# Where the second norm's weight and bias are applied: on stored rows by VectorE, or on transposed rows by ScalarE

**Trace summary.** The page is one execution under the profiler, slowest core; times in us unless marked ns, Lnnn a source line. Parts: engine busy times, 40 slices in busy tenths (PEclk is TensorE's granted clock), DMA queues, the critical chain, the costliest instruction groups (busy, mean ns, idle before and its releaser), DMA issues. The chain is left out here.

```text
span 2398.3 us, 47343 instructions
## 1 busy us (share of the span) xinstructions
PE 2246.4 (94%) x18025; PEld 1343.6 (56%) x18025; DVE 1878.7 (78%) x3723; ACT 1511.6 (63%) x3190; POOL 496.1 (21%) x405
## 2 busy tenths in 40 slices
PE   4995999999999999999999999999996787999997
PEld 2553545544545454455445454454444676999997
DVE  3552998998998989989999899899824796666664
ACT  2541387787787877877878778778772212545443
POOL 0001000120201201202001001011004304777765
PEclk9997699999999999999999999999987798999999
DMA  5997325254253352541533525515015454444541
GB/s 154 292 270 225 36 28 64 30 68 57 31 74 46 47 64 34 68 56 29 73 46 46 64 34 68 60 24 74 11 20 162 147 167 115 109 110 120 126 117 32
DMA packets 145221, 203.78 MB, mean 85 GB/s; under 512 B 61227, under 2 KB 108033, under 8 KB 136705
## 3 DMA queue, kind: packets, MB, share of 16 engines
q1 hardware_dynamic: 132736, 191.11, 40.6%
q0 software_dynamic: 12288, 10.05, 3.1%
HBM read 134.24 MB, written 71.83 MB: 86 GB/s over the span
## 5 line engine op out<-in xcount | busy, mean ns | idle before, releaser
L686 DVE TENSOR_REDUCE rowmax<-m_banks 128x1 f32<-128x512 f32 (+3 forms) x2560 | 1377.3, 602 | 135.3 <-PE m_banks L613 83.1
L654 ACT ACTIVATE probs<-s_banks 128x512 f32<-128x512 f32 (+3 forms) x2560 | 1182.3, 540 | 325.9 <-PE s_banks L601 162.7
L601 PE MATMUL s_banks<-qs,ks 50*128 50x512 f32 (+3 forms) x2560 | 852.7, 432 | 8.7 <-ACT probs L654 5.8
L613 PE MATMUL m_banks<-ks,qs 48*128 48x512 f32 (+3 forms) x2560 | 830.1, 432 | 28.9 <-PEq L88 21.7
L601 PEld LDWEIGHTS s_banks<-qs,ks 50*128 50x128 f32 x2560 | 409.7, 186 | 388.4 <-ACT probs L654 373.3
L634 PE MATMUL v_bank<-probs,vs 128*32 128x512 f32 (+3 forms) x5120 | 608.1, 547 | 0.3
L613 PEld LDWEIGHTS m_banks<-ks,qs 48*128 48x128 f32 x2560 | 422.4, 189 | 235.8 <-DVE rowmax L686 183.4
L547 POOL CAST nparts<-negmax 128x16 fp32r<-128x16 f32 x64 | 12.6, 196 | 1176.3 <-DVE negmax L692 1176.3
L1433 PE MATMUL e_banks<-w_parts,hid_parts 128*128 128x256 f32 x1536 | 192.3, 287 | 1.6 <-DVE hid_parts L1352 1.4
L573 PE MATMUL m_banks<-c_identb,c_later_row 64*128 64x64 bf16 x1024 | 192.6, 197 | 0.0
L573 PE MATMUL m_banks<-c_identb,c_later_row_swapped 64*128 64x64 bf16 x1024 | 192.3, 197 | 0.0
(11 more groups left out here) (186 smaller groups left out, 1871.4 us busy)
## 6 DMA issues: line engine op xcount, KB each, us to landing
w<-in_L_ffn_fc_w SPq DMA_DIRECT2D x32, 1024.0 KB
qs<-q_scratch SPq DMA_DIRECT2D x96, 256.0 KB, 8.3
ks<-k_scratch SPq DMA_DIRECT2D x96, 256.0 KB, 10.1
q_scratch<-parts SPq DMA_DIRECT2D x64, 256.0 KB, 4.3
k_scratch<-parts SPq DMA_DIRECT2D x64, 256.0 KB, 4.5
v_scratch<-vt SPq DMA_DIRECT2D x16, 512.0 KB, 7.7
v_in<-v_scratch SPq DMA_DIRECT2D x32, 256.0 KB, 11.1
qs<-mrows SPq DMA_DIRECT2D x512, 2.0 KB
```

The costliest lines, as they stand in the source:

```text
L601: ins = pe.matmul(bank, ks[rows, slot, h // 2, k * P:(k + 1) * P], qs[rows, slot, h // 2, q * CH + first:(q + 1) * CH], start=True, stop=n ...
L613: ins = pe.matmul(bank[:, 0:width], qs[rows, slot, h // 2, t * P:(t + 1) * P], ks[rows, slot, h // 2, c * CH:c * CH + width], start=True, ...
L654: act.activation(probs[:, n % PR, 0:width], s_banks[:, (NS * group + n) % SRING, 0:width], ACT.Exp, scale=SCALE).then_inc(p_ready, 1)
L686: dve.tensor_reduce(out, scores, AX.X, ALU.max).then_inc(m_used, 1)
```

**Timings so far.**

- time, median of 3 executions: 2394.55 us (2393.84 to 2403.82)
- profiled execution: span 2398.3 us; no time of its own apart from the span is on record
- busy TensorE matmul, VectorE, ScalarE, GpSimd: 2246.4, 1878.7, 1511.6, 496.1 us
- stage C's busy stretch: about 1826 to 1915 us of the span
- stage E: from about 2003 us to the end

**Reference program.**

```python
xn = layernorm(x)                                   # x: 2 x 2048 x 256, float32
x + attention(xn) + ffn(xn)

# ffn, from the second norm on (T = 4096 tokens, D = 256, E = 16 experts, C = 512 places each)
hidden = resid + (ctx @ o_w + o_b)
xt = layer_norm(hidden, ln2_w, ln2_b).reshape(T, D) # (h - mean) * rsqrt(var + eps) * ln2_w + ln2_b
logits = xt @ router_w                              # 16 experts, two chosen for each token
xin = einsum("tec,td->ecd", dispatch, xt)           # the rows of each expert
h = gelu(einsum("ecd,edf->ecf", xin, fc1_w) + fc1_b)
eout = (einsum("ecf,efd->ecd", h, fc2_w) + fc2_b) * 0.8
```

**Modification.** The two passes over the stored rows go, so that the rows in DRAM are normalized without weight and bias. Where these rows are transposed, the features lie on the partitions, and ScalarE's copy out of PSUM applies weight and bias as one column each: once for the router, and for each expert. The experts' low part needs the whole value beside the rounded high part, so ScalarE writes it to a new tile, `x_whole`, with a second activation, and VectorE subtracts from that tile where it read PSUM before. The weight and bias are loaded as columns where they were broadcast to all partitions. Two waits keep the order of buffers that the removed passes kept.

```diff
--- before.py
+++ after.py
@@ -853,6 +853,7 @@
                 dve.wait_ge(biased, c + 1)
                 if c >= 2:
                     dve.wait_ge(sums_ready, c - 1)
+                    dve.wait_ge(xt_ready, c - 1)
                 for half in range(2):
                     pair = slice(2 * half, 2 * half + 2)
                     dve.wait_ge(front_ready, c * FRONT + half + 1)
@@ -871,6 +872,8 @@
 
                 u, now = c % 2, xt_now[:, c % 2]
                 dve.wait_ge(std_ready, c + 1)
+                if c > 0:
+                    dve.wait_ge(xt_ready, c)
                 settle(dve.reciprocal(rstd[:, :], std[:, u, :]))
                 if c >= 2:
                     dve.wait_ge(xt_stored[u], 16 * (c // 2))
@@ -878,10 +881,7 @@
                 for j in range(TPC):
                     last = dve.tensor_scalar(now[:, j, :], hidden[:, u, j, :], meanvar[:, u, j, 0:1], rstd[:, j:j + 1],
                                              ALU.subtract, ALU.mult)
-                settle(last)
-                settle(dve.tensor_tensor(now, now, const["ln2w"][:, :].unsqueeze(1).to_broadcast([P, TPC, D]), ALU.mult))
-                dve.tensor_tensor(now, now, const["ln2b"][:, :].unsqueeze(1).to_broadcast([P, TPC, D]),
-                                  ALU.add).then_inc(xt_ready, 1)
+                last.then_inc(xt_ready, 1)
 
             dve.wait_ge(last_sums_in, 16 * GH)
             dve.reciprocal(rec[:, :], sums[:, :]).then_inc(last_rec_ready, 1)
@@ -899,14 +899,15 @@
 
             def back(c):
                 for k in range(BACK):
-                    src, out = banks[:, k, :], None
+                    src, out, how = banks[:, k, :], None, {}
                     if k < KD:
                         out = xtT[:, k, :]
+                        how = {"scale": const["ln2w"][:, k:k + 1], "bias": const["ln2b"][:, k:k + 1]}
                     else:
                         out = logits[:, c * TPC:(c + 1) * TPC, :]
                         src = src[:, 0:TPC * E].rearrange("p (j e) -> p j e", e=E)
                     act.wait_ge(back_ready, c * BACK + k + 1)
-                    act.activation(out, src, ACT.Copy).then_inc(back_out, 1)
+                    act.activation(out, src, ACT.Identity, **how).then_inc(back_out, 1)
 
             root(0)
             for c in range(NCH):
@@ -1236,6 +1237,7 @@
         w2_parts = sb("w2_parts", [P, 2, FB, D], F32R)
         scaled = sb("scaled", [P, 2, CAP // P, D])
         xinT = sb("xinT", [P, 2, KD, CAP], F32R)
+        x_whole = sb("x_whole", [P, KD, CAP])
         hid = sb("e_hid", [P, HRING, CAP])
         hid_parts = sb("hid_parts", [P, 2, FB, CAP], F32R)
         eout = sb("eout", [P, 2, CAP // P, D])
@@ -1334,7 +1336,7 @@
                 e = i * 2 + u
                 for h in range(KD):
                     dve.wait_ge(x_high, e * KD + (h + 1))
-                    dve.tensor_tensor(xinT[:, LO, h, :], banks[:, XBANK + h, :], f32(xinT[:, HI, h, :]),
+                    dve.tensor_tensor(xinT[:, LO, h, :], x_whole[:, h, :], f32(xinT[:, HI, h, :]),
                                       ALU.subtract).then_inc(x_split, 1)
                 if first:
                     return
@@ -1374,7 +1376,9 @@
             def rows(e):
                 for h in range(KD):
                     act.wait_ge(turned, e * KD + (h + 1))
-                    act.activation(xinT[:, HI, h, :], banks[:, XBANK + h, :], ACT.Copy).then_inc(x_high, 1)
+                    how = {"scale": const["ln2w"][:, h:h + 1], "bias": const["ln2b"][:, h:h + 1]}
+                    act.activation(xinT[:, HI, h, :], banks[:, XBANK + h, :], ACT.Identity, **how)
+                    act.activation(x_whole[:, h, :], banks[:, XBANK + h, :], ACT.Identity, **how).then_inc(x_high, 1)
 
             def expert(i, u, more):
                 e = i * 2 + u
@@ -1463,11 +1467,11 @@
         loads.append((const["wu"][DC:2 * DC, 2, :], w["W_uv"]))
         for name, key in (("qw", "q_w"), ("kw", "k_w"), ("vw", "v_w"), ("ow", "o_w"), ("Wo", "W_o"), ("rw", "router_w")):
             loads.append((const[name][:, :, :], w[key].rearrange(halves, p=P)))
-        for name, key in (("ln2w", "ln2_w"), ("ln2b", "ln2_b"), ("ob", "o_b")):
-            loads.append((const[name][:, :], w[key].rearrange("(a d) -> a d", a=1).to_broadcast([P, D])))
+        loads.append((const["ob"][:, :], w["o_b"].rearrange("(a d) -> a d", a=1).to_broadcast([P, D])))
         loads.append((b1_rows[:, :], w["fc1_b"].rearrange("e (f p) -> (e f) p", p=P)))
         columns = [(const[name][:, :], w[key].rearrange("(h p) -> p h", p=P))
-                   for name, key in (("ln1w", "ln1_w"), ("ln1b", "ln1_b"), ("qb", "q_b"), ("kb", "k_b"))]
+                   for name, key in (("ln1w", "ln1_w"), ("ln1b", "ln1_b"), ("qb", "q_b"), ("kb", "k_b"),
+                                     ("ln2w", "ln2_w"), ("ln2b", "ln2_b"))]
         v_bias = w["v_b"].rearrange("(g h d) -> h d g", h=GH, d=HD)
         columns += [(const["vb"][h * VW:h * VW + HD, :], v_bias[h]) for h in range(GH)]
         ALL = 16 * (len(loads) + len(columns))
@@ -1537,7 +1541,7 @@
     with ExitStack() as ctx:
         shapes = {"wd": [P, KD, 2 * DC], "wu": [P, 3, D], "qw": [P, KD, D], "kw": [P, KD, D], "vw": [P, KD, D],
                   "ow": [P, KD, D], "Wo": [P, KD, D], "rw": [P, KD, E], "vb": [P, HG], "ob": [P, D],
-                  "ln1w": [P, KD], "ln1b": [P, KD], "qb": [P, KD], "kb": [P, KD], "ln2w": [P, D], "ln2b": [P, D],
+                  "ln1w": [P, KD], "ln1b": [P, KD], "qb": [P, KD], "kb": [P, KD], "ln2w": [P, KD], "ln2b": [P, KD],
                   "b1T": [P, E * F // P], "ident": [P, P], "upper": [P, P], "ones": [P, P], "eps": [P, 1]}
         const = {n: ctx.enter_context(nc.sbuf_tensor(f"c_{n}", s, F32)) for n, s in shapes.items()}
         for n in ("identb", "later_col", "later_col_swapped", "later_row", "later_row_swapped"):
```

**After the run.** Change in run time: -0.48%.

| | before | after |
|---|---|---|
| time, median of 6 executions | 2396.35 us (2388.61 to 2403.82) | 2385.26 us (2373.64 to 2388.24) |
| profiled execution: time; span | span 2398.3 us | 2387.34 us; span 2385.6 us |
| the norm's stage, first projection to last logits | 91.2 us (1823.7 to 1914.9) | 76.7 us (1827.7 to 1904.4) |
| TensorE / VectorE busy in it | 70.2 / 69.5 us | 64.3 / 49.2 us |

The ratio is 0.9952, with a 95% interval of 0.9929 to 0.9975: about 11.5 us faster, between 6 and 17.

A forecast was written before the change was run, and what follows sets the result against it. TensorE's transposes were taken to wait for VectorE's two passes, with TensorE's work and the loads setting the pace afterwards. Waits 15.0 plus clock 3, less 1 and 1.3, gave about 16 us off: 2378.5 us, range 2368 to 2390.

The forecast's parts named there:

- faster by over 0.5%: Whole kernel's time: outcome given chance 0.66, against 0.29 for within 0.5% and 0.05 for slower.
- TensorE's 15.0 us of waits for the last pass come off.: Second norm's stage: TensorE's transposes idle 15.0 us for VectorE's last pass; all of it counted as gain.
- chunk 0's rows would be ready 6.6 us earlier: Second norm's stage: with both passes gone, chunk 0's rows are ready at about 1840 instead of 1846.6 us.
- Unless GpSimd's multiply delays the next VectorE instruction just as much.: Chunk 0 of the norm's stage: exception to its earlier rows, if GpSimd's 5.56 us multiply holds up another VectorE instruction; no chance given.
- About 3 us, because the clock should stay up.: Norm's stage: shorter waits keep TensorE's clock, 0.50 in the last 13 us, up longer; gain about 3 us.
- Identity with two column operands, 0.78 us, gives back about 1 us.: Norm's stage: ScalarE's copies take 0.78 instead of 0.60 us, costing about 1 us over eight chunks.
- In the expert stage 1.3 us, once, and 5 us of slack for later experts.: Expert stage: two more activations delay the first matmuls about 1.3 us; later experts' weight split has 5 us of slack.

**Why the prediction was right about the direction and the size, and where its steps missed.**

**The main cause.** The change made the kernel 11.5 us faster (ratio 0.9952, interval 0.9929 to 0.9975) because VectorE's two passes, weight and bias on each chunk of 512 rows, left the stage that forms the second norm. With the passes left out and nothing put in their place the stage took 74.2 instead of 91.2 us, 17.0 less, and the time fell to 0.9923 of that before (0.9895 to 0.9951). ScalarE's longer activations gave 2.5 us of the stage back (76.7 us in the changed kernel). In the middle of the stage, from chunk 1's moments to VectorE's last instruction on the rows, VectorE had been the fuller engine by far; before and after the change (length of the stretch; busy us of TensorE, its weight loads, VectorE, ScalarE, GpSimd; TensorE's granted clock as a share of full speed; DMA share; GB/s):

```profile
1834.27:1906.34 72.07, 52.06 (x254) 44.72 (x252) 64.50 (x131) 10.67 (x27) 37.57 (x15) 0.77 0.61 175
```

```profile
1837.85:1893.81 55.96, 45.71 (x248) 39.45 (x246) 44.13 (x115) 12.42 (x27) 35.97 (x16) 0.87 0.74 221
```

VectorE was busy for 64.5 of 72.1 us before, TensorE for 52.1; after it they were busy for 44.1 and 45.7 of 56.0.

**The time, 2378.5 us in a range of 2368 to 2390.** The median measured was 2385.26 us, inside the range, against 2396.35 before. The sum was 16 us; by the ratio the change is worth 6 to 17 us. The likeliest outcome was put at "faster by over 0.5%", with 0.66; the measured ratio is 0.48% below 1, just on the other side of that bound.

**"TensorE's 15.0 us of waits for the last pass come off."** 11.7 us came off; 3.3 stayed, 2.87 of them in chunk 0, where the transposes now wait for the normalization itself. That chunk 0's rows would be ready 6.6 us earlier held: the first transposes came 16.4 instead of 23.0 us after the first projection.

**The step that failed is the reading behind that term: that the passes cost because the transposes stood waiting behind them.** With the passes put back on VectorE behind the signal that the rows are ready, so that no transpose waits for them, the stage still took 88.1 us and the time was that of before (ratio 1.0000, 0.9971 to 1.0029). So 11.4 of the removal's 17.0 us (88.1 - 76.7) are time that VectorE spends on the passes and that delays the next chunk though nobody waits for them, and 5.6 us are left for their place ahead of the signal. VectorE's time is here more than the passes' bare 1.23 us each: 10.3 of the 11.4 us arose before chunk 2's transposes, where chunk 0's two passes took 5.42 and 3.25 us beside GpSimd's work. With GpSimd's multiply cut to 8 columns in both kernels, the passes behind the signal cost 8.1 us of stage (84.3 against 76.2) and took 8.3 us longer than undisturbed, beside GpSimd's additions. The times of that pair don't show the 8.1 us (0.9951 and 0.9958 of the time before), so it rests on one trace of each kernel. How VectorE's cost divides between the passes themselves and the waiting beside GpSimd stays open. The row with 15.0 us of idle time named the last pass as the releaser; it did not say whether that pass's place or the time of all VectorE's work was at fault. VectorE's own wait for TensorE before its residual additions doesn't say it either: 11.0 us before, 14.8 after, and 7.6 with the passes merely left out.

**"Unless GpSimd's multiply delays the next VectorE instruction just as much."** It did delay one, and that cost little. GpSimd's multiply of 128x2048 values ended 1 us into chunk 1's normalization, two additions of 2.39 us followed it at once, and the normalization took 6.18 us. But with the multiply cut to 8 columns the changed kernel's stage got only 0.5 us shorter, while the kernel before got 5.9 us shorter. The Trainium skill, page "SBUF — State Buffer", section "SBUF: two separate sides", calls the port pair that VectorE and GpSimd share an exclusive lock: of a GpSimd instruction that reads SBUF and a VectorE one with two inputs in SBUF, such as these passes, whichever starts first holds it for the whole instruction, and the other blocks. The traces agree for the passes: one took 5.40 us beside a multiply of 5.56 us, and 1.23 us with the multiply cut.

**"About 3 us, because the clock should stay up."** It was 5.8 us: the stage's matmuls, the same 320 instructions, sum to 66.0 instead of 71.8 us, at a granted clock of 0.81 instead of 0.74 of full speed, means over two levels (0.50 is 1.2 GHz, 1.00 is 2.4). The direction held, the term was sized at half. The last 13 us stayed slow, though, where the prediction had placed the gain. The stage's end after the change, from the wait before chunk 6's transposes on:

```profile
1892.10:1904.45 12.35, 10.29 (x48) 9.39 (x48) 1.56 (x5) 3.53 (x7) 0.00 (x0) 0.53 0.25 85
```

The granted clock there is 0.53, near 0.50 as before. The gain came earlier in the stage.

**"Identity with two column operands, 0.78 us, gives back about 1 us."** The activation took 0.774 us, but the term was mis-sized: TensorE waited 2.7 us more before the logits (8.4 against 5.7), since two such activations stand in a row in each chunk and both lengthen the wait, to 1.10 us in six chunks and 0.87 in two, from 0.69 to 0.74 before. The Trainium skill, page "ScalarE: Activation LUTs", section "What ACT_TABLE_LOAD costs", gives about 93 ns for each column operand; the trace agrees, with 0.774 - 0.596 = 0.178 us for two.

**"In the expert stage 1.3 us, once, and 5 us of slack for later experts."** Both held. The first matmuls wait 2.83 instead of 1.49 us, and the experts' period stayed at 23.3 us: a weight split that ended at 2113.7 us was needed at 2117.6, 3.8 us of slack. Not counted was that the first expert then ran 3.3 us shorter, 27.8 instead of 31.0 us, so the stage gained 2 us on the whole. All four kernels traced with ScalarE's new form show 27.5 to 27.8 us there, and the three without it 29.6 to 31.05. The rows that differ in that expert are these, before and after:

```profile
2011.80 11.04 POOL L1289 TENSOR_SCALAR b<-b 128x4096 f32<-128x4096 f32 x1 [3.77 <-DMA b<-in_L_ffn_fc_b]
2012.87 11.19 DVE L1352 TENSOR_TENSOR hid_parts<-e_hid,hid_parts 128x512 fp32r<-128x512 f32 x5 [0.47 <-ACT e_hid L1387]
```

```profile
2000.17 10.59 POOL L1291 TENSOR_SCALAR b<-b 128x4096 f32<-128x4096 f32 x1 [2.87 <-DMA b<-in_L_ffn_fc_b]
2002.24 9.75 DVE L1354 TENSOR_TENSOR hid_parts<-e_hid,hid_parts 128x512 fp32r<-128x512 f32 x5 [2.16 <-ACT e_hid L1391]
```

Beside GpSimd's scaling of the second bias five of VectorE's low parts of the hidden values took 11.19 us before and 9.75 after, where later ones take 0.69 us each. The scaling starts 5.7 us after the first matmul before the change and 3.6 after it, so VectorE is free again sooner in TensorE's work. That this shift is the cause was not tried by itself.

**Where the rest of the gain went.** The stages sum to 16.5 us of gain, close to the 16 predicted, and the spans differ by 12.7. That closeness is in part luck: against the forecast the waits gave 3.3 us less, the clock 2.8 more, ScalarE cost 1.7 more and the expert stage came out 3.3 better, and these misses nearly cancel. The 4 us between were lost ahead of the change: the end of the attention, the same instructions in both, ran at a granted clock of 0.50 in the profiled execution after the change and 0.80 in the one before. At about 1803 us the execution after was still 1.0 us ahead; the stage began 4.0 us later. Over the seven kernels traced, the entry into the stage lies between 1816.4 and 1829.0 us, which blurs a change of 11.5 us in any single execution.

**What to carry to other kernels.**

Idle time that a row puts down to the last instruction of a chain is not yet a latency: compare how long the releasing engine and the waiting one are busy in that stretch. If the releasing engine is the fuller (64.5 against 52.1 of 72.1 us here), work should leave it, and moving it behind the signal can bring little: here 3.1 us of stage (91.2 to 88.1) where taking the passes off VectorE brought 14.5, and, with GpSimd's multiply in place, no time that could be measured. Where a copy out of PSUM is needed anyway, a scale and bias that become one column each after a transpose are cheap: 0.18 us more for a 128x512 copy here, two of them in each chunk, against two VectorE passes of 1.23 us for 128x1024 values. They are not free where another engine waits for the copy: 2.7 us over the stage.

**What the runs showed of the hardware.**

- VectorE's float32 normalization, which reads one tensor and two columns, is delayed beside GpSimd too: four in a row took 6.18 us beside the end of a multiply and two additions of 2.39 us, and 1.38 us in the same chunk with the multiply cut, when no GpSimd instruction but the start of one addition overlapped them.
- The same attention code, in its last 23 us, ran at a granted clock of 0.80 in one execution and 0.50 in another, and the stage behind it began 4.0 us later in the second.
